# A software-pipelined prologue for a fused attention and feed-forward layer: two row tiles per period, twelve x buffers, rotation in place

**Profile.** How to read it: one execution, slowest core, us unless ns; L and a number is a source line. 1 busy time by engine, 2 the same in 40 slices (tenths; PEclk the granted TensorE clock), 3 DMA queues, 4 the chain that set the end, 5 groups by cost and what they waited for, 6 DMA issues and landing times.

```text
span 2430.3 us, 46541 instructions; the slowest of 8 cores (2425.5 to 2430.3 us)
## 1 busy us (share of the span) xinstructions
PE 2251.2 (93%) x16384; PEld 1113.4 (46%) x16384; DVE 1029.8 (42%) x2088; ACT 1238.7 (51%) x1450; POOL 105.9 (4%) x199
## 2 busy tenths in 40 slices
PE   3557999989999999999898999999999999999998
PEld 2334545545554555544443444444444444444444
DVE  3445556475757658585742122221312113221322
ACT  3446989979898998989896101011110101111110
POOL 0001000000000000000000000000101000000000
PEclk9779999999999999999999999999999999999999
DMA  6323201212112030300043647565655656565553
GB/s 177 100 68 55 45 8 32 38 34 49 25 34 43 19 62 12 60 13 6 10 95 104 177 147 212 152 204 152 199 158 156 202 152 204 146 210 153 170 153 104
DMA packets 117308, 251.64 MB, mean 104 GB/s; under 512 B 14688, under 2 KB 25568, under 8 KB 114784
## 3 DMA queue, kind: packets, MB, share of 16 engines
q1 hardware_dynamic: 101376, 181.03, 25.7%
q0 software_dynamic: 15712, 67.65, 12.1%
HBM read 250.72 MB, written 44.04 MB: 121 GB/s over the span
## 4 chain that ended last, share of the span: by engine, by line
PE 80%; ACT 6%; DVE 5%; issue 5%; DMA 3%; SPq 0%; DVEq 0%; ACTq 0%; POOLq 0%
PE CC L546 18%; PE SS L688 13%; PE FF L546 10%; PE SS L625 8%; PE FF L702 7%; PE SS L702 7%; PE CC L688 6%; PE FF L688 6%; ACT PR L774 4%; PE SS L715 2%; PE CC L715 2%; DMA lnx<-wsc 2%; ACT xnT L740 1%; ACT lnx L733 1%; DVE nrm L816 1%
## 5 line engine op out<-in xcount | busy, mean ns | idle before, releaser
L774 ACT ACTIVATE PR<-SS 128x1024 bf16<-128x1024 f32 (+1 forms) x1088 | 1009.5, 1005 | 102.9 <-PE SS L625 93.8
L546 PE MATMUL CC<-PR,VT 64*128 64x512 bf16 (+3 forms) x3456 | 491.9, 361 | 32.6 <-DVE nrm L816 15.6
L625 PE MATMUL SS<-QK 64*128 64x512 bf16 (+3 forms) x2304 | 421.9, 361 | 19.3 <-ACT PR L774 12.5
L688 PE MATMUL SS<-xnT,lnx 128*128 128x512 bf16 x1536 | 339.5, 379 | 2.8 <-DMA lnx<-wsc 2.8
L546 PE MATMUL FF<-xnT,wqk 64*128 64x512 bf16 x1792 | 290.4, 376 | 5.1 <-PE FF L546 3.0
L546 PEld LDWEIGHTS CC<-PR,VT 64*128 64x128 bf16 x3456 | 179.8, 94 | 177.8 <-issue 108.4
L688 PEld LDWEIGHTS SS<-xnT,lnx 128*128 128x128 bf16 x1536 | 150.1, 98 | 184.5 <-issue 3.8
L702 PE MATMUL FF<-lnx,QK 128*128 128x512 bf16 x768 | 228.4, 379 | 0.0
L702 PE MATMUL SS<-lnx,QK 128*128 128x512 bf16 x768 | 228.4, 379 | 0.0
L625 PEld LDWEIGHTS SS<-QK 64*128 64x128 bf16 x2304 | 135.7, 94 | 192.4 <-issue 138.6
L797 ACT ACTIVATE rsc<-FF 128x512 bf16<-128x512 f32 x32 | 17.4, 594 | 374.1 <-PE FF L702 374.1
(11 more groups left out here) (96 smaller groups left out, 1843.9 us busy)
## 6 DMA issues: line engine op xcount, KB each, us to landing
lnx<-wsc SPq DMA_DIRECT2D x576, 256.0 KB, 2.7
wsc<-wf_l POOLq DMA_DIRECT2D x72, 256.0 KB, 3.9
VT<-x POOLq DMA_DIRECT2D x32, 512.0 KB, 9.7
out<-VT POOLq DMA_DIRECT2D x56, 256.0 KB, 3.6
lnx<-x SPq DMA_DIRECT2D x17, 512.0 KB, 5.4
ctx_d<-cbs SPq DMA_DIRECT2D x64, 128.0 KB, 1.9
VT<-x SPq DMA_DIRECT2D x15, 512.0 KB, 5.6
wqk<-ctx_d POOLq DMA_DIRECT2D x4, 1024.0 KB, 14.2
```

What stands on the lines that cost most here:

```text
L546: return pe.matmul(out, w[r], x[r], start=start, stop=stop, skip_group_check=True, tile_position=(64 * h, 0))
L625: mm = pe.matmul(Sl[(s + 1) % 2][:, h * 512 + off:h * 512 + off + w], Ks[g % 2][64 * h:64 * h + 64, j * 128:(j + 1) * 128], q[64 * h:64 * ...
L688: mm = pe.matmul(b, W[n % NW][:, d * 128:(d + 1) * 128], xnT3[:, d, t * 512:(t + 1) * 512], start=(d == 0), stop=(d == NDC - 1), skip_grou ...
L774: act.activation(P3[s % 10][:, :, 0:w], Sl3[s % 2][:, :, 0:w], AF.Exp, scale=0.125).then_inc(s_exp, 1)
```

**Old kernel.**

| | before |
|---|---|
| time, median of 3 runs | 2433.16 us (2432.72 to 2434.96) |
| profiled execution, its own time | 2432.51 us |
| its span on the slowest core | 2430.3 us |
| busy share TensorE / ScalarE / VectorE | 93% / 51% / 42% |
| chain that ended last: TensorE / ScalarE / VectorE / DMA | 80% / 6% / 5% / 3% |

**Task.**

```python
xn = _layernorm(x)
q, k, v = xn @ Wq.T + bq, xn @ Wk.T + bk, xn @ Wv.T + bv       # split in 16 heads
q, k = _apply_rope(q), _apply_rope(k)
scores = where(causal, q @ k.T / sqrt(64), -inf)
s = softmax(scores) @ v @ Wo.T + bo
h = silu(xn @ wg.T) * (xn @ wu.T)
out = x + s * silu(h @ wd.T)
```

**Patch.** Prologue: x gets 12 buffers (the probability buffers `PR` and part of `nrm` lend room), normalized tiles 4. ScalarE and VectorE loop over periods of two row tiles; each stage of a row tile stands one or more periods behind the stage that it needs. One of four transposed row tiles is copied out by VectorE, not ScalarE. Queries and keys are written where they stay and are rotated there; the rotations of token tiles 0 to 3 follow the loop, those of 4 to 6 are jobs in the attention. The projections of token tile 7 for the first head pair are filler. The prologue's four PSUM areas change order, and the tables are loaded after all of x. Plan: vector jobs are taken by earliest deadline, and the rehearsal's costs at the change of a half differ (`CROSS`). The next value weights and their bias are loaded by the general rule.

```diff
+NROPED = 4
+CROSS = 230
@@ Plan._order
-            f += more[0] + [("P", 0, tt, 0)] + more[1] + [("V", 0, tt, 0)]
+            f += more[0] + ([("P", 0, tt, 0)] if tt + 1 < nIT else []) + more[1]
+            f += [("V", 0, tt, 0)] if tt + 1 < nIT else []
         self.npre = len(f)
+        f += [("P", 0, nIT - 1, 0), ("V", 0, nIT - 1, 0)]
...
+            if g == 0:
+                due[kind, g, tt, 0], early[kind, g, tt, 0] = 6 if kind == "P" else 8, -1
@@ Plan._rehearse
-                            c_at = max(c_at, ended[half - 1] + to_pe - 60)
+                            c_at = max(c_at, ended[half - 1] + CROSS)
...
-                        ended[half] = pe + 170
+                        ended[half] = pe
@@ Plan._vector_jobs
+        for tt in range(NROPED, self.nIT - 1):
+            n, end = self.at["P", 0, tt, 0], self.first[0, tt] - 4
+            arrive += [(end - 20, end, n, "Q"), (end - 20, end, n, "K")]
...
+                    now = min(waiting, key=lambda a: (a[1], a[2], a[3] != "Q"))
@@ build_program
-        xl = ([lnx[:, i * 2048:(i + 1) * 2048].bitcast(F32) for i in range(3)]
-              + [Vs[2][:, i * 2048:(i + 1) * 2048].bitcast(F32) for i in range(3)])
-        xnb = [lnx[:, 6144 + i * 1024:6144 + (i + 1) * 1024] for i in range(3)]
+        xl = [buf[:, i * 2048:(i + 1) * 2048].bitcast(F32)
+              for buf, n in ((lnx, 3), (Vs[2], 3), (PR, 5), (nrm, 1)) for i in range(n)]
+        xnb = [lnx[:, 6144 + i * 1024:6144 + (i + 1) * 1024] for i in range(3)] + [cbs]
+        NX = 12
...
-        pre = [FF, SS[:, 0:1024], SS[:, 1024:2048], CC]
+        pre = [SS[:, 0:1024], FF, SS[:, 1024:2048], CC]
@@ gpsimd
-                pool.wait_ge(s_fill, 2 * plan.at["V", 0, nIT - 1, 0] + 2)
-                pool.dma_start(out=wv_s, in_=wv_l[1]).then_inc(s_wv, 16)
-                pool.dma_start(out=wq_s[0], in_=wq_l[2]).then_inc(s_wq[0], 16)
-                pool.dma_start(out=wk_s[0], in_=wk_l[2]).then_inc(s_wk[0], 16)
@@ sync
-                load_tables(0)
                 load_bias(0)
                 for rt in range(4, nRT):
                     load_x(rt)
-                    if rt % 4 == 3:
-                        load_tables(rt // 4)
+                for tt in range(nIT):
+                    load_tables(tt)
@@ tensor
-                for k in range(4):
+                for k in (0, 2):
                     pe.wait_ge(s_pev[k], 2 * len(range(k, NPRE, 4)))
@@ scalar
-                    if tt > 0:
-                        act.wait_ge(s_rope, 2 * tt)
-                    act.activation(qe[1], pre[n % 4][:, 512:1024], AF.Identity, bias=bks[:, 0:1]).then_inc(s_pev[n % 4], 1)
-
-                for u in range(nIT + 1):
...
+                    act.activation(Ks[0][:, tt * 512:tt * 512 + 512], pre[n % 4][:, 512:1024], AF.Identity,
+                                   bias=bks[:, 0:1]).then_inc(s_pev[n % 4], 1)
+
+                for q in range(2 * nIT + 2):
+                    if q < 2 * nIT:
+                        scale(2 * q)
+                    if 1 <= q <= 2 * nIT:
+                        norm(2 * q - 2)
+                        norm(2 * q - 1)
+                    if q >= 2:
+                        tokens_evict(2 * q - 4)
+                        if q % 2 == 0:
+                            tokens_evict(2 * q - 3)
+                    if q >= 5 and q % 2 == 1:
+                        if q == 5:
                             act.wait_ge(s_small, 48)
+                        keys_evict((q - 5) // 2)
@@ vector
-                        dve.wait_ge(s_rope, 2 * tt - 1)
-                    dve.tensor_scalar(qe[0], pre[n % 4][:, 0:512], bqs[:, 0:1], None, ALU.add).then_inc(s_pev[n % 4], 1)
-
-                for u in range(nIT + 2):
...
+                    dve.tensor_scalar(Qs[tt], pre[n % 4][:, 0:512], bqs[:, 0:1], None, ALU.add).then_inc(s_pev[n % 4], 1)
+
+                def tokens_evict(rt):
+                    n = plan.at["T", 0, rt // 4, rt % 4 // 2]
+                    dve.wait_ge(s_fill, tokens_done(rt))
+                    b = pre[n % 4][:, rt % 2 * 512:rt % 2 * 512 + 512].bitcast(BF16)
+                    dve.tensor_copy(xnT4[:, :, rt, :], b.rearrange("p (a c) -> p a c", a=NDC, c=128)).then_inc(s_pev[n % 4], 1)
+
+                for q in range(2 * nIT + 4):
+                    if q < 2 * nIT:
+                        ln_stats(2 * q)
+                        ln_stats(2 * q + 1)
+                    if 1 <= q <= 2 * nIT:
+                        ln_shift(2 * q - 2)
+                    if q >= 4 and q % 2 == 0:
+                        tokens_evict(2 * q - 5)
+                    if q >= 6 and q % 2 == 0:
+                        queries_evict((q - 6) // 2)
+                    if q >= 7 and q % 2 == 1:
+                        n = plan.at["V", 0, (q - 7) // 2, 0]
                         dve.wait_ge(s_fill, 2 * n + 2)
                         values_evict(n, pre[n % 4], s_pev[n % 4])
+                    if q >= 2 * nIT:
+                        n = plan.at["P", 0, q - 2 * nIT, 0]
                         for what in ("Q", "K"):
                             for _ in rope(what, n):
                                 pass
```

More of the change, by code:

```diff
@@ L112, in _order @@
         for kind, g, tt, _ in f[self.npre:]:
-            if kind == "V":
+            if g == 0:
+                due[kind, g, tt, 0], early[kind, g, tt, 0] = 6 if kind == "P" else 8, -1
+            elif kind == "V":
                 used = [g_old for g_old in range(2 * g) for v in (2 * g, 2 * g + 1) if VSLOT[g_old] == VSLOT[v]]
@@ L130, in _order @@
         self.at = {k: n for n, k in enumerate(f)}
[L131 to L135, removed]
     def _columns(self, s):
@@ L148, in _rehearse @@
         s = -1
-        while s + 1 < n or pi < len(self.pieces):
+        while s + 1 < n or pi < len(self.pieces) or fi < len(self.due):
             if s + 1 < n:
@@ L152, in _rehearse @@
                 pe = max(pe, exp_done[s - 1] + to_pe if s >= 1 else 0) + unit * cols / 512
-                begin = max(act, pe + to_act, ended[self.freed[s - 9] - 1] + to_act if s >= 9 else 0)
+                begin = max(act, pe + to_act, ended[self.freed[s - 9] - 1] + 170 + to_act if s >= 9 else 0)
                 act = begin + (921 if cols == 512 else 510)
@@ L225, in _vector_jobs @@
                 nxt = [evicted[k] - 1 for k in range(n + 1, len(self.fill)) if self.fill[k][0] == "P"]
-                end = min(nxt[:1] + [self.first[g, tt] - 2])
-                arrive += [(s, 0, n, "Q", end), (s, 0, n, "K", end)]
+                end = min(nxt[:1] + [self.first[g, tt] - 3])
+                arrive += [(s, end, n, "Q"), (s, end, n, "K")]
+        for tt in range(NROPED, self.nIT - 1):
+            n, end = self.at["P", 0, tt, 0], self.first[0, tt] - 4
+            arrive += [(end - 20, end, n, "Q"), (end - 20, end, n, "K")]
         for G, s in ends.items():
-            arrive.append((s + 1, 1, G, "N", ends.get(G + 1, 1 << 30) - 1))
+            arrive.append((s + 1, ends.get(G + 1, 1 << 30) - 1, G, "N"))
         arrive.sort(key=lambda a: (a[0], a[1], a[2], a[3] != "Q"))
-        self.jobs = [(kind, n) for _, _, n, kind, _ in arrive]
-        self.jobs_ops, self.norm_slot = {}, {}
+        self.jobs, self.jobs_ops, self.norm_slot = [], {}, {}
         fixed = {}
@@ L240, in _vector_jobs @@
                 fixed[s] = fixed.get(s, 0) + 300
-        k, op, credit = 0, 0, 0.0
+        self.rope_at = {}
+        for tt in range(NROPED):
+            self.rope_at["Q", 0, tt], self.rope_at["K", 0, tt] = 2 * tt, 2 * tt + 1
+        now, op, credit, waiting = None, 0, 0.0, []
         for s in range(-1, self.last_slot + 14):
             credit = min(max(credit + 920 - fixed.get(s, 0), 100), 600)
-            urgent = max([q for q in range(k, len(arrive)) if arrive[q][4] <= s and arrive[q][0] <= s], default=-1)
-            while k < len(arrive) and arrive[k][0] <= s and (credit > 0 or k <= urgent):
-                credit -= cost[arrive[k][3]][op]
+            while arrive and arrive[0][0] <= s:
+                waiting.append(arrive.pop(0))
+            while now or waiting:
+                urgent = any(a[1] <= s for a in waiting + ([now] if now else []))
+                if credit <= 0 and not urgent:
+                    break
+                if not now:
+                    now = min(waiting, key=lambda a: (a[1], a[2], a[3] != "Q"))
+                    waiting.remove(now)
+                    self.jobs.append((now[3], now[2]))
+                    if now[3] != "N":
+                        _, g, tt, _ = self.fill[now[2]]
+                        self.rope_at[now[3], g, tt] = len(self.rope_at)
+                credit -= cost[now[3]][op]
                 self.jobs_ops[s] = self.jobs_ops.get(s, 0) + 1
                 op += 1
[L249 to L253, removed]
+                if op == len(cost[now[3]]):
+                    if now[3] == "N":
+                        self.norm_slot[now[2]] = s
+                    now, op = None, 0
```

(74 more changed lines are left out.)

**Predicted.** The prediction took the prologue as bound by round trips between engines: 27 us start plus 16 periods of 6.5 us end at 131 us against 204.6 us, saving 73 us; less 8 and 1 us, 2368 us, range 2350 to 2394 us.

**Effect.** Change in run time: -4.1%.

The changed kernel takes 2334.45 us (median of 4, 2333.14 to 2335.4) against 2433.16 us: 98.7 us less, a ratio of 0.9593 with a 95% interval of 0.9576 to 0.9609. The profiled execution's span is 2332.5 us.

The account below looks back on a forecast made before the run.

Parts of the forecast that it names:

- bound by round trips: Prologue before the change: a token tile takes 24.25 us because engines wait round each other in program order; no engine fills it.
- the six x buffers: Prologue loop before the change: only six buffers of x, named beside the round trips, with no size of its own.
- the staging tiles: Prologue loop before the change: only one query and one key staging tile, named beside the round trips, with no own size.
- the busiest engine would set the period: Prologue loop after the change: the busiest engine sets a period, with a little waiting; estimated 6.5 us per period.
- 13 us per tile, 6.5 us per period: Prologue loop after the change: estimated time per token tile and per period; 16 more periods end at 131 us.
- little waiting: Prologue loop after the change: small allowance on top of the busiest engine's time, with no size of its own.
- The start: Prologue's start: 5.2 MB, six x tiles and four weight blocks, at 227 GB/s make 23 us; with 4 us to issue, 27 us.
- The price of the filler: Attention: the last tile's projections as filler, 4 blocks of 1.95 us, cost 8 us; waits at its start 1 us.
- The way to the other side: Prologue: low clock and waits stay, tile keeps 24 us, about 12 us go, 8 plus some 10 return: 2439 us; slower 0.04.

**Why the time came out below the predicted range.**

The main cause of the 98.7 us is the program order on ScalarE and VectorE. With the old order put back alone the kernel took 2414.58 us, 80.1 us more than the changed kernel; about 5 us of that, by its trace, come from rotations which that run set in a row before the first causal masks. With the new order kept, but 6 buffers of x, the rotations in the loop and the last tile in the prologue, it took 2357.92 us, 75.2 us less than the kernel before. The other parts are small beside it, each measured by undoing it: 12 buffers of x 6.7 us (2341.19 us), rotations out of the loop 9.8 us (2344.29 us), the last tile as filler about 9 us (2343.3 to 2343.8 us). All that the change brought without the new order is 18.6 us (2433.16 - 2414.58).

What the order does is seen in the chain of waits. A token tile is 512 rows, worked in two periods; P is its query and key projections, V its value projection, and an eviction copies a result out of PSUM. In the old order a token tile goes round norm, transposes, eviction, P, V and value eviction, each engine standing in its own list behind a result of the same turn: 24.25 us in the kernel before, still 21.5 us with deep buffers and no rotations. With each stage a period behind what it needs, the chain stays on TensorE from 41 to 101 us and a tile takes 9.9 us.

The clock is part of that, as a consequence: with the old order put back TensorE's own program was unchanged, and yet its granted clock fell to 0.74 to 0.83 in the 20 us stretches from 40 to 140 us. That is a mix of the full level of 2.4 GHz (1.00) and the half level of 1.2 GHz (0.50): it was 1.00 from 88 to 92 us, where TensorE was busy 0.92 of 4 us, 0.50 from 94 to 98 us, and 1.00 again from 100 to 102 us, after TensorE had run almost without a gap. TensorE does P and V in two halves each. The halves on the chain of one tile, from 89 to 112 us, took 3.62, 2.46, 3.57 and 2.18 us; in the new order, with TensorE busy 96% of the time, the clock was 1.00 and a half took 1.88 to 1.92 us. For that tile, of 22.6 us, these differences sum to 4.2 us, and two groups of eight transposes, 1.01 us each against 0.61 us at the full clock in the same run, add 0.8 us. So of the 12.7 us by which the tile is longer than 9.9 us about two fifths, 5.0 us, is the clock, and the rest is time in which the chain stands on ScalarE, VectorE and the hand-overs between engines. The Trainium skill's page "TensorE: Matmul & The Clock Gate" (Part 1) gives 426.7 and 215.7 ns from start to start of a 512-column matmul at the two levels; for the eight steps of a P half an estimate from that is 1.69 us of difference, and this trace's is 3.62 - 1.90 = 1.72 us, so it agrees.

Point by point:

- That the prologue was bound by round trips and not by an engine was right. Of the two causes that the prediction named with it, the six x buffers were worth only 6.7 us, and the staging tiles were not tried alone.
- That the busiest engine would set the period was right: it was TensorE, busy for 9.54 of the 9.9 us of a tile. The size of that term was the failed step: "13 us per tile, 6.5 us per period" against 9.9 us. From the sixth row tile's landing to the first exponential, 16 periods took (105.9 - 25.1) / 16 = 5.05 us; this one term is 16 x 1.45 = 23 us of the 34 us missed. The number stood in the rows: TensorE's 13.1 us per tile were read at a clock of 0.74, and 13.1 x 0.74 = 9.7 us is an estimate of its work at full clock. VectorE's 10.8 us held 3.9 us of rotations that the change takes out. The prediction said in words that TensorE's time would become shorter and that the rotations leave the loop, and then kept 13 us.
- The "little waiting" allowed for in the loop was not needed: with a period of slack at each hand-over TensorE was busy 19.28 of 20 us.
- The start, 27 us until six x tiles are in, was nearly right (25.1 us), but by luck. Its 5.2 MB count four weight blocks as large as an x tile, where the trace has three loads of 0.25, 0.25 and 0.5 MB; and its rate of 227 GB/s is that of 20 to 40 us with 6 buffers, where 12 buffers moved 320 GB/s. The chain of the kernel before has the same x tile landing at 24.85 us, so the time could be read directly. This term is 2 us of the 34 us.
- The price of the filler (the last tile's projections, done between score steps) was too high: 8 us, and 1 us for waits, were charged, and the stretch of the attention grew by 2.7 us on the slowest cores. With the last tile back in the prologue it was about 2 us shorter, for 6.9 us of TensorE work: most of the filler cost no time there. So in sum nothing was given back: the kernel gained the same 98.7 us as its prologue. The 9 us charged are the rest of the 34 us.
- The way to the other side, the low clock and the round trips staying, is what the old order with all the other parts gives: 21.5 us per tile at a clock of 0.74 to 0.83, though 2414.58 us and not 2439 us. It did not come about because the order changed.

Left open: the copying of one token tile in four by VectorE was moved with the order in all runs, so its share is not known. Rotation in place, the fourth normalized buffer, the order of the PSUM areas and the new plan of the attention stood in all runs; with the old order all of these and the rest together brought 18.6 us. And the changed kernel's chain still waits 8.18 us, from 122.00 us on, for the next value weights, as the kernel before did for 7.22 us from 202.18 us; no run took that away.

**What to carry to other kernels.**

When engines wait round each other in program order, first lay the stages one period apart; here the period then fell to the busiest engine, and buffers, moved work and filler were worth 7 to 10 us each beside some 75 us. To price such a change, take each engine's work per tile from the rows, leave out what the change removes, multiply TensorE's busy time by the granted clock if the new loop will keep it busy (9.7 us here, against 9.54 us measured), and take the largest; this loop, with a period of slack at each hand-over, needed next to no waiting on top. Work that becomes filler can cost less than its duration in the next stage: here about 2 of 6.9 us.

**What the hardware showed.**

Eight cores with TensorE busy 96% of the time from 40 to 100 us kept a granted clock of 1.00 there, and 0.995 to 0.997 over the whole kernel. Reading x, a core moved 320 GB/s from 20 to 40 us with 12 buffers (315 GB/s in the old order) and 227 GB/s with 6 in the kernel before; with the changed kernel cut to 6 buffers alone it was 177 GB/s. The DMA engines' share of busy time was 1.00 with 12 buffers, and 0.73 and 0.65 with 6: with 6 buffers too few loads were outstanding to keep them busy.
